# Where the last layer's bias is added: a GpSimd addition into the residual rows, or a product with ones per 128 rows

## The edit

The preparation of the split bias and the product with ones go away, together with the wait for them. GpSimd adds the bias to the loaded residual rows of each block, in place, one instruction of 128 x 2048 for a block, once the load has landed; VectorE's last addition waits for that instead of for the load. The first matmul of each last-layer product now opens the PSUM bank.

```diff
@@ -1396,10 +1396,8 @@
         self.nc = nc
         self.halves = [sb(f"w{n + 1}_half", [P, 2, *shape], F16) for n, shape in enumerate(MLP_SHAPES)]
         self.biases, self.b4 = sb("biases", [P, 5]), sb("b4", [P, 512])
-        self.b4_part, self.b4_left = sb("b4_part", [P, 3, 512], BF16), sb("b4_left", [P, 2, 512])
-        self.b4_terms, self.ones = sb("b4_terms", [P, 512], BF16), sb("ones4", [P, P], BF16)
         self.neg = sb("neg", [P, 4, 512])
-        self.loaded, self.step, self.high, self.low = (sems.new(n) for n in ("constants_in4", "bias_step", "weight_high4", "weight_low4"))
+        self.loaded, self.biased, self.high, self.low = (sems.new(n) for n in ("constants_in4", "rows_biased", "weight_high4", "weight_low4"))
 
     def weights_high(self, act, weights, mlp_in):
         act.wait_ge(mlp_in["weights"], 80)
@@ -1412,28 +1410,6 @@
             dve.wait_ge(self.high, n + 1)
             self.nc.vector.scalar_tensor_tensor(out=w_half[:, 1], in0=w, scalar=UP, in1=w_half[:, 0],
                                                 op0=ALU.mult, op1=ALU.subtract).then_inc(self.low, 1)
-
-    def bias_terms(self, pool, ident, mlp_in):
-        nc, b4, b4_part, b4_left, b4_terms, step = self.nc, self.b4, self.b4_part, self.b4_left, self.b4_terms, self.step
-        pool.wait_ge(self.loaded, 32)
-        pool.wait_ge(mlp_in["weights"], 80)
-        nc.gpsimd.memset(self.ones[:], 1.0).then_inc(step, 1)
-        nc.gpsimd.tensor_scalar(b4[:], b4[:], UP, None, ALU.mult).then_inc(step, 1)
-        left = b4[:]
-        for k in range(3):
-            pool.wait_ge(step, 2 + 2 * k)
-            nc.gpsimd.tensor_copy(b4_part[:, k], left).then_inc(step, 1)
-            if k < 2:
-                pool.wait_ge(step, 2 + 2 * k + 1)
-                nc.gpsimd.tensor_tensor(b4_left[:, k], left, b4_part[:, k], ALU.subtract).then_inc(step, 1)
-                left = b4_left[:, k]
-        pool.wait_ge(step, 7)
-        for k in range(3):
-            nc.gpsimd.tensor_scalar(b4_part[:, k], b4_part[:, k], ident[:, 0, k:k + 1], None, ALU.mult).then_inc(step, 1)
-        pool.wait_ge(step, 10)
-        nc.gpsimd.tensor_tensor(b4_terms[:], b4_part[:, 0], b4_part[:, 1], ALU.add).then_inc(step, 1)
-        pool.wait_ge(step, 11)
-        nc.gpsimd.tensor_tensor(b4_terms[:], b4_terms[:], b4_part[:, 2], ALU.add).then_inc(step, 1)
 
 
 def graph_attention(nc, sems, block, made, d, psum, edge_dram, srow_dram, parts_dram, enc_dram, node, x_parts, words, mlp_in, h_room):
@@ -1565,7 +1541,6 @@
                     dst = enc_v[bass.ds(b, 1), :, s, columns(gr)].rearrange("o p k -> (o p) k")
                     pool.dma_start(dst, src).then_inc(enc_stored, 16)
 
-            constants.bias_terms(pool, mlp_views(words)[1], mlp_in)
             for gr in range(GROUPS):
                 with pool.Fori(0, BLOCKS) as b:
                     store(gr, b)
@@ -1812,7 +1787,7 @@
         weights, ident, enc0 = mlp_views(words)
         constants = made["constants"]
         w1, w2, w3, w4 = constants.halves
-        biases, b4_terms, ones, neg = constants.biases, constants.b4_terms, constants.ones, constants.neg
+        biases, b4, neg, rows_biased = constants.biases, constants.b4, constants.neg, constants.biased
         def inside(parts, offset, dt, *shape):
             size, names = 1, "abcd"[:len(shape)]
             for n in shape:
@@ -1826,7 +1801,7 @@
         a1, a2, a3 = (inside(x_parts[0], at, F16, 2, t, QW) for at, t in ((24576, 2), (28672, 1), (30720, 2)))
         full = inside(x_parts[0], 34816, F32, 5, QW)
         x1 = inside(x_parts[1], 0, F32, 2, SUBS, 512)
-        weights_in, constants_in, bias_step = mlp_in["weights"], constants.loaded, constants.step
+        weights_in, constants_in = mlp_in["weights"], constants.loaded
         enc_in = [mlp_in["enc"], sem("enc_in4")]
         x_in, out_stored = ([sem(f"{n}{i}") for i in range(2)] for n in ("x_in4", "out_stored"))
         neg_done, exp_done, elu_done, turned, turn_high, turn_low = (sem(n) for n in ("neg_done", "exp_done4", "elu_done", "turned4", "turn_high", "turn_low"))
@@ -1889,6 +1864,15 @@
                 if b < BLOCKS:
                     load_x1(b, b % 2)
 
+        @block.gpsimd
+        def _(pool):
+            pool.wait_ge(constants_in, 32)
+            for b in range(BLOCKS):
+                rows = x1[:, b % 2]
+                pool.wait_ge(x_in[b % 2], (b // 2 + 1) * 16)
+                nc.gpsimd.tensor_tensor(rows, rows, b4[:].rearrange("p (o k) -> p o k", o=1).broadcast_to([P, SUBS, 512]),
+                                        ALU.add).then_inc(rows_biased, 1)
+
         @block.tensor
         def _(pe):
             def turn(b, par, tiles):
@@ -1899,10 +1883,10 @@
                         last = nc.tensor.transpose(psum[:, t % 2, s * P:(s + 1) * P], enc[par][:, s, t * P:(t + 1) * P], ident[:, 0])
                     last.then_inc(turned, 1)
 
-            def products(out, tiles, stationary, moving, fresh=True):
+            def products(out, tiles, stationary, moving):
                 for t in range(tiles):
                     for a, b in ((0, 0), (0, 1), (1, 0)):
-                        last = nc.tensor.matmul(out, stationary(a, t), moving(b, t), start=(fresh and t == 0 and a + b == 0),
+                        last = nc.tensor.matmul(out, stationary(a, t), moving(b, t), start=(t == 0 and a + b == 0),
                                                 stop=(t == tiles - 1 and a == 1))
                 return last
 
@@ -1912,12 +1896,10 @@
 
             def last_layer(b, subs):
                 pe.wait_ge(relu_low, b * 5 + 5)
-                pe.wait_ge(bias_step, 12)
                 for s in subs:
                     pe.wait_ge(out_done, b * SUBS + s + 1)
-                    nc.tensor.matmul(psum[:, 6 + s % 2, :], ones[:], b4_terms[:], start=True, stop=False)
                     products(psum[:, 6 + s % 2, :], 2, lambda a, t: a3[:, a, t, s * P:(s + 1) * P],
-                             lambda b, t: w4[:, b, t, :], False).then_inc(last_done, 1)
+                             lambda b, t: w4[:, b, t, :]).then_inc(last_done, 1)
 
             def step(i, par, half_i):
                 for o in range(2):
@@ -2017,10 +1999,10 @@
                 dve.wait_ge(relu_done, i * 5 + k + 1)
                 nc.vector.tensor_tensor(dst[:, 1, tile], full[:, k], dst[:, 0, tile], ALU.subtract).then_inc(relu_low, 1)
 
-            def output(b, par, subs, n_in):
+            def output(b, par, subs):
                 for s in subs:
                     dve.wait_ge(last_done, b * SUBS + s + 1)
-                    dve.wait_ge(x_in[par], n_in * 16)
+                    dve.wait_ge(rows_biased, b + 1)
                     nc.vector.scalar_tensor_tensor(out=x1[:, par, s], in0=psum[:, 6 + s % 2, :], scalar=1.0 / UP,
                                                    in1=x1[:, par, s], op0=ALU.mult, op1=ALU.add).then_inc(out_done, 1)
 
@@ -2033,13 +2015,13 @@
                     if k == 0 and exists(i + 2):
                         signs(i + 2, par, half_i + 2)
                 if exists(i - 1):
-                    output(i - 1, 1 - par, (0, 1), half_i + par)
+                    output(i - 1, 1 - par, (0, 1))
                 if exists(i):
                     low(i, 2)
                 if exists(i + 2):
                     elu(i + 2, par)
                 if exists(i - 1):
-                    output(i - 1, 1 - par, (2, 3), half_i + par)
+                    output(i - 1, 1 - par, (2, 3))
                 if exists(i):
                     for k in (3, 4):
                         low(i, k)
```

## What the kernel has to compute

```python
h = jax.nn.elu(h)
enc = jnp.transpose(h, (1, 0, 2)).reshape(x.shape[0], -1)
out = jax.nn.relu(enc @ W1.T + b1)        # 512 -> 256
out = jax.nn.relu(out @ W2.T + b2)        # 256 -> 128
out = jax.nn.relu(out @ W3.T + b3)        # 128 -> 256
out = out @ W4.T + b4                     # 256 -> 512
...
x = x + out
```

## The kernel as it stood

| what | value |
|---|---|
| three executions, median (lowest to highest) | 3068.77 us (3065.55 to 3069.91) |
| the profiled execution: its own time, its span | 3071.05 us, 3069.4 us |
| granted TensorE clock, mean | 0.988 |
| PE busy over the span | 3001.8 us (98%) |
| DVE busy over the span | 2463.1 us (80%) |
| ACT busy over the span | 2071.6 us (67%) |
| POOL busy over the span | 265.2 us (9%) |

### Its profile

The page is one execution under the profiler, slowest core; times in us unless marked ns, Lnnn a source line. Parts: engine busy times, 40 slices in busy tenths (PEclk is TensorE's granted clock), DMA queues, the critical chain, the costliest instruction groups (busy, mean ns, idle before and its releaser), DMA issues. The chain is left out here.

```text
span 3069.4 us, 86594 instructions
## 1 busy us (share of the span) xinstructions
PE 3001.8 (98%) x28894; PEld 2373.0 (77%) x28902; DVE 2463.1 (80%) x4418; ACT 2071.6 (67%) x3270; POOL 265.2 (9%) x328
## 2 busy tenths in 40 slices
PE   8999999999999999999989899999999999999998
PEld 4557666666666666666656899999999999999954
DVE  4666888888888888888888988888888888888875
ACT  2553544444544444544465799999999999999765
POOL 0220000000000000000143420000000000000000
PEclk8999999999999999999999999999999999999999
DMA  5443323333333332223341511111124111111144
GB/s 189 169 163 100 76 76 79 76 78 78 86 89 89 89 89 70 80 75 79 76 130 63 178 46 53 54 50 51 53 85 154 50 53 55 52 57 56 55 158 151
DMA packets 206957, 269.24 MB, mean 88 GB/s; under 512 B 13168, under 2 KB 153968, under 8 KB 204400
## 3 DMA queue, kind: packets, MB, share of 16 engines
q1 hardware_dynamic: 197296, 224.93, 22.5%
q0 software_dynamic: 9408, 40.90, 7.7%
HBM read 270.71 MB, written 62.19 MB: 108 GB/s over the span
## 5 line engine op out<-in xcount | busy, mean ns | idle before, releaser
L1758 PE MATMUL psum<-x_parts,h_room 128*128 128x195 bf16 (+1 forms) x16384 | 1169.6, 235 | 15.8 <-DVE h_room L1638 8.5
L1758 PEld LDWEIGHTS psum<-x_parts,h_room 128*128 128x128 fp8e4 x16384 | 1167.2, 98 | 18.2 <-DVE words L1284 7.6
L1582 ACT ACTIVATE h_room<-s_row,gate_d 128x512 int8<-128x512 f32 x1792 | 1100.1, 708 | 49.0 <-DVE h_room L1632 27.8
L1632 DVE TENSOR_TENSOR h_room<-h_room 128x512 int32<-128x512 int32 x512 | 354.2, 692 | 83.8 <-issue 31.4
L577 PE MATMUL psum<-v,prob 128*128 (+1 forms) x1024 | 389.9, 381 | 13.7 <-DVE prob L712 13.4
L799 ACT ACTIVATE weight<-strip 128x512 f32 x256 | 161.3, 630 | 339.7 <-DVE strip L650 335.4
L579 PE MATMUL psum<-v,prob 128*128 (+1 forms) x1024 | 389.9, 381 | 0.0
L578 PE MATMUL psum<-v,prob 128*128 (+1 forms) x1024 | 389.7, 381 | 0.0
L1638 DVE TENSOR_TENSOR h_room<-h_room 128x512 int32<-128x512 int32 x512 | 351.8, 687 | 5.8 <-issue 4.8
L559 PE MATMUL psum<-h_t,g 128*128 128x256 f16 x3072 | 339.5, 273 | 2.4 <-DVEq L637 2.4
L559 PE MATMUL psum<-h_t_odd,g 128*128 128x256 f16 x3072 | 338.0, 273 | 0.0
(11 more groups left out here) (195 smaller groups left out, 2819.1 us busy)
## 6 DMA issues: line engine op xcount, KB each, us to landing
adj<-adjT SPq DMA_DIRECT2D x256, 256.0 KB, 2.6
h_room<-edge_dram SPq DMA_DIRECT2D x64, 512.0 KB, 4.0
edge_dram<-adjT POOLq DMA_DIRECT2D x32, 512.0 KB, 10.9
s_row<-srow_dram SPq DMA_DIRECT2D x64, 256.0 KB, 3.2
key_t<-keyT SPq DMA_DIRECT2D x8, 1024.0 KB, 6.0
x_tile<-x SPq DMA_DIRECT2D x32, 256.0 KB, 2.8
value_t<-valueT SPq DMA_DIRECT2D x8, 1024.0 KB, 5.7
ht_dram<-h_stage SPq DMA_DIRECT2D x16, 512.0 KB, 2.8
```

What stands on the lines that cost most here:

```text
L1582: ins = nc.scalar.activation(gate[:, c % RING, a], s_row[:, h % 2], ACT.Sign, scale=1.0, bias=node["gate_d"][:, t:t + 1, gr * GROUP + h])
L1632: nc.vector.tensor_tensor(words_of(lower[:, slot]), words_of(gate[:, slot]), words_of(edges[:, t:t + CHUNK, :]), ALU.bitwise_and).then_inc ...
L1758: return nc.tensor.matmul(psum[:, h % 2 * SUBS + s, cols], stationary, x[:, h, tile].rearrange("p q c -> p (q c)"), start=start, stop=stop ...
```

## Forecast, written ahead of the run

In middle perceptron steps the waits run through TensorE, with ScalarE's path level within 0.08 us. Gains of at most 0.4 us (steps 1 to 5) and 2.6 us (6 to 8) make about -2.8 us: 3066 us, range 3062 to 3071.

## On the chip

Change in run time: +0.82%.

The changed kernel took 3093.03 us (median of four; 3091.28 to 3095.13) beside 3067.16 us for the kernel before on the same chip: ratio 1.0082, 95% interval 1.007 to 1.0094. It is slower by 25.9 us. The profiled execution has a span of 3092.4 us; the one before had 3069.4 us.

A forecast was written before the change was run, and what follows sets the result against it.

The forecast's parts named there:

- work for an idle engine: GpSimd's bias addition, loaded a step before use: some 6 us for 2048 columns, within a 15.6 us step, so VectorE should not wait.
- The way to the other side: Additions slow VectorE's low half and ELU by half to whole: 1.4 us in five steps, 3073 us; slower by over 0.2%: 0.07.
- Products that come back only in part: Perceptron: of 32 products with ones, 7.0 us of TensorE work, about 2.8 us returns, as ScalarE's path is level.
- at most 0.08 us: Steps 1 to 5, which prepare a later block's ELU: each of 20 products gives at most this, 0.4 us together.
- The last three steps: Steps 6, 7 and 8, with no ELU to prepare: TensorE's work counts, 12 products of 0.22 us give 2.6 us.

## Review

### Why the prediction was wrong

The cause, outright: while GpSimd's addition runs, a VectorE instruction with two SBUF inputs that comes behind it does not. In seven places that instruction was a low half, the small subtraction of 0.69 us between two layers for which TensorE's next products wait. The seven were 24.9 us too long, and in five of the seven places TensorE, idle meanwhile, came back at a granted clock of 0.72 to 0.85. From the first transposes to the last addition of VectorE the perceptron took 145.7 us before, 170.8 us after, and 141.4 us with the addition alone left out: the additions cost 29.4 us and the rest of the change gives 4.4 us there. With the addition left out the whole kernel took 3061.45 us, with all of the change 3093.03 us.

Point by point:

- **The addition was called work for an idle engine, for which VectorE should not have to wait.** This is the step that failed. It was to take some 6 us and took 4.50 us. But the residual rows land 1 to 3 us before a low half in steps 2 to 7 of the pipeline, since the store of the rows before them (4.3 us) and their load into the same buffer (5.5 us) follow a block's last addition. GpSimd starts at once, and the low half is held to the addition's end: 3.94, 2.71 and 1.90 us instead of 0.69 in steps 2 to 4. The prediction looked for a data dependency, and this conflict has none. A wait for data exists too, in one place: with the low half reading PSUM, so that it was no longer held, VectorE's last addition for the first block waited 3.52 us for GpSimd, which could begin only behind its own stores of the last attention head. In the changed kernel the longer hold covered that wait.
- **The way to the other side was named and sized too small.** The prediction had a rival in which the additions slow VectorE's low half and its ELU addition by a half to the whole of their length, 1.4 us in each of five steps, to 3073 us. The hold lasts for what is left of the 4.50 us, however short the held instruction is: 1.2 to 3.4 us in steps 2 to 7, and 9.6 us in step 1, where two additions came back to back. The ELU addition was not slowed (2.28 us on average before and after), since it stands behind the held low half on the same engine. TensorE's clock added 1.4 to 2.6 us in three of the steps.
- **The conflict could have been read from the trace before.** There GpSimd prepared the split bias beside VectorE (L1436 is one of its additions), and L1638, a VectorE instruction with two SBUF inputs, was held in the same way:

```profile
1779.76 1.49 POOL L1436 TENSOR_TENSOR b_terms<-b_terms,b_part 128x512 bf16<-128x512 bf16 x1
1780.16 1.64 DVE L1638 TENSOR_TENSOR h_room<-h_room 128x512 int32<-128x512 int32 x1
...
1781.86 1.46 PE L1758 MATMUL psum<-x_parts,h_room 128*128 128x195 bf16 x16 [2.33 <-DVE h_room L1638]
```

  L1638 has a median of 0.684 us; here it took 1.64 us, ended 0.55 us behind GpSimd's instruction, and TensorE waited 2.33 us for it. The Trainium skill, "SBUF — State Buffer", section "Who interferes with whom", says that a VectorE instruction with two SBUF inputs contends with a GpSimd instruction that reads SBUF and not with one that only writes. The runs agree: with the low half reading one operand from PSUM it took 0.69 us inside an addition, beside a GpSimd fill of 3.51 us it took 0.69 us, beside a GpSimd copy 2.80 us. GpSimd's multiplications in the trace before do not fit it, as the last section shows, and there the trace decides. The same page, section "SBUF: two separate sides", says that whichever starts first has the shared pair of ports for the whole instruction. The runs agree for the additions: where VectorE's ELU addition was ahead by 0.08 us, GpSimd's took 6.60 us instead of 4.51.
- **The preparation of the split bias was left out of the sum.** The prediction counted the products alone. In the kernel before, the preparation held VectorE twice at 1778.6 to 1781.8 us, and TensorE stood idle for 2.33 us. In none of the five traces without the preparation does TensorE stop there, and from the start of that stretch of products (1754.20 us before) to the perceptron's first transposes they take 1.7 to 3.1 us less. So it is a gain of some 2.3 us.
- **Products that come back only in part.** Removing 7.0 us of products with ones was said to give 2.8 us, since ScalarE's path in a middle step is as long as TensorE's, to within 0.08 us. With the addition left out the gain in the perceptron was 4.4 us. The mechanism held in steps 2 to 5: only 0.23 us of 0.86 us came back, because TensorE then waits for the low half. The term "at most 0.08 us" for each step was too small, since it was read from a weight load's start (2991.22 us), and the product behind it begins at 2991.44. Step 1, counted with them, gave its whole 0.87 us. The last three steps gave 2.6 us, as forecast.

The sum that the runs support: minus 2.3 us (preparation), minus 4.4 us (products), plus 29.4 us (low halves held by additions, with the clock) is plus 22.7 us, beside 23.0 us between the two profiled spans and 25.9 us between the medians. An earlier addition that misses every low half was not tried.

### What to carry to other kernels

An idle engine is not free if it reads SBUF beside VectorE on the critical path: before moving elementwise work to GpSimd, look which VectorE instructions with two SBUF inputs fall into its time, and count what is left of the GpSimd instruction, up to its whole length, as the price of each. A place in the old trace where the same kinds of instruction already overlap shows whether they conflict. Where the move is wanted, give VectorE one operand in PSUM: with that one change the additions stayed and the time was back at that of the kernel before (3067.59 us, ratio 0.9998), though still 6.1 us above the kernel without them.

### What the runs showed of the hardware that was not expected

- Two additions back to back let VectorE in only behind the second: one low half took 10.28 us. Between two copies (7.63 us together) it came in behind the first, after 4.90 us. The copies had a wait between them, and a gap of 0.13 us, which the additions had not; whether that made the difference was not tried.
- A held VectorE instruction of 0.69 us ends about 0.55 us behind the GpSimd instruction, whether that is an addition or a copy.
- Not every GpSimd instruction that reads SBUF held VectorE to its end. In the trace before, GpSimd multiplied f32 rows by a constant, and a VectorE instruction with two SBUF inputs ran inside it in 0.71 us, near its usual 0.69:

```profile
1765.16 1.54 POOL L1421 TENSOR_SCALAR b<-b 128x512 f32<-128x512 f32 x1
1765.63 0.71 DVE L1632 TENSOR_TENSOR h_room<-h_room 128x512 int32<-128x512 int32 x1 [0.56 <-ACT h_room L1582]
```

  Beside three multiplications of bf16 rows by a column (1.60, 2.23 and 1.61 us) such instructions took 0.68 to 0.96 us. The second multiplication was 0.6 us longer than the other two, so there GpSimd may have been the one that waited. Why these let VectorE in is open.
